# Attention scores of a two-layer token kernel: bfloat16 parts on 96 rows, or fp32 on 32-row groups, four heads at a time

**Trace summary.** How to read it: one execution, slowest core, us unless ns; L and a number is a source line. 1 busy time by engine, 2 the same in 40 slices (tenths; PEclk the granted TensorE clock), 3 DMA queues, 4 the chain that set the end, 5 groups by cost and what they waited for, 6 DMA issues and landing times.

```text
span 2853.6 us, 72037 instructions
## 1 busy us (share of the span) xinstructions
PE 2405.9 (84%) x25654; PEld 1758.4 (62%) x25654; DVE 2210.0 (77%) x5279; ACT 1551.3 (54%) x2689; POOL 703.4 (25%) x777
## 2 busy tenths in 40 slices
PE   3788888888888888888888888888888888888886
PEld 2456666666666666666666666666666666666665
DVE  6578788788788788788788788788788788787764
ACT  0456556556556556555556555555555555555643
POOL 1222222222222222222222222222222222222220
PEclk9799999999999999999999999999999999999998
DMA  7322322322322322322322322322321321331000
GB/s 155 72 45 63 72 48 59 72 49 58 72 52 56 72 54 53 72 56 51 72 58 50 72 61 47 72 62 45 72 66 41 72 67 42 71 69 41 4 6 7
DMA packets 204417, 166.18 MB, mean 58 GB/s; under 512 B 18006, under 2 KB 204366, under 8 KB 204366
## 3 DMA queue, kind: packets, MB, share of 16 engines
q1 hardware_dynamic: 204366, 165.49, 26.0%
HBM read 155.81 MB, written 9.63 MB: 58 GB/s over the span
## 4 chain that ended last, share of the span: by engine, by line
DVE 52%; PE 38%; issue 9%; DVEq 1%; ACT 1%; POOL 0%; ACTq 0%; POOLq 0%
DVE smax L1037 8%; PE psum L587 7%; PE psum L693 7%; PE psum L641 6%; DVE split L882 6%; DVE split L880 5%; PE psum L624 4%; DVE x L1002 4%; PE psum L696 3%; PE psum L609 3%; DVE normed L897 2%; DVE heads L888 2%; DVE qk_rest L871 2%; PE psum L722 2%; DVE nt L907 2%
## 5 line engine op out<-in xcount | busy, mean ns | idle before, releaser
L587 PE MATMUL psum<-ident,split 98*128 98x98 bf16 x6144 | 436.7, 234 | 262.5 <-DVE heads L888 243.9
L453 ACT ACTIVATE probs<-psum 98x784 f32<-98x784 f32 x768 | 609.4, 839 | 55.9 <-PE psum L609 51.1
L609 PE MATMUL psum<-heads 128*98 128x196 bf16 x4608 | 576.4, 255 | 42.7 <-ACT probs L453 26.4
L587 PEld LDWEIGHTS psum<-ident,split 98*128 98x128 bf16 x6144 | 392.2, 114 | 323.6 <-DVE heads L888 257.2
L436 POOL TENSOR_TENSOR split<-qk_rest,split 98x384 bf16<-98x384 f32 x256 | 235.1, 938 | 1394.6 <-DVE split L873 1394.6
L609 PEld LDWEIGHTS psum<-heads 128*98 128x98 bf16 x4608 | 398.3, 125 | 219.7 <-issue 122.6
L465 ACT COPY heads<-psum 128x784 bf16<-128x784 bf16 x384 | 315.7, 822 | 313.3 <-PE psum L587 313.3
L888 DVE COPY heads<-psum 128x784 bf16<-128x784 bf16 x384 | 216.5, 564 | 254.2 <-PE psum L587 240.0
L1037 DVE TENSOR_REDUCE smax<-psum 98x4 f32<-98x784 f32 x384 | 360.8, 968 | 30.1 <-PE psum L609 29.8
L624 PE MATMUL psum<-probs,values 128*32 128x196 f32 x6144 | 350.5, 348 | 1.1 <-ACT probs L453 1.1
L693 PE MATMUL psum<-w_two,x2T 96*98 96x384 f32 (+3 forms) x1024 | 303.3, 418 | 0.3 <-DVE smax L1037 0.3
(11 more groups left out here) (146 smaller groups left out, 3646.9 us busy)
## 6 DMA issues: line engine op xcount, KB each, us to landing
x_rows<-in_x_dram SPq DMA_DIRECT2D x768, 196.0 KB, 4.1
out_dram<-result SPq DMA_DIRECT2D x64, 147.0 KB
heads<-n_L_attn_qkv_weight_dram SPq DMA_DIRECT2D x1, 432.0 KB, 4.3
heads<-in_L_ffn_W_qkv_dram SPq DMA_DIRECT2D x1, 432.0 KB, 5.9
nat_b<-in_L_ffn_B_lora_dram SPq DMA_DIRECT2D x6, 48.0 KB, 4.0
nat_proj<-_L_attn_proj_weight_dram SPq DMA_DIRECT2D x1, 144.0 KB, 4.5
nat_proj<-in_L_ffn_W_proj_dram SPq DMA_DIRECT2D x1, 144.0 KB, 4.6
nat_a<-in_L_ffn_A_dram SPq DMA_DIRECT2D x1, 96.0 KB, 6.0
```

The costliest lines, as they stand in the source:

```text
L453: nc.scalar.activation(probs[k][0:HALF, g % 2, 2 * (p % 2):2 * (p % 2) + 2, :], src, ACT.Exp, scale=SCALE).then_inc(exped[k], 1)
L587: mm = nc.tensor.transpose(to[:, at:at + HALF], split[k][:, 1 - a, s, 2 * u + h, :], ident16[0:HALF, 0:HALF])
L609: mm = nc.tensor.matmul(bank(S0 + 2 * (p % 2) + h)[0:HALF, s * TOK:s * TOK + TOK], hd[:, lhs, s * HALF:s * HALF + HALF], hd[:, 1 - lhs, :] ...
```

**Starting point.**

| | before |
|---|---|
| median of three runs | 2858.14 us |
| the profiled execution | 2855.29 us, its span 2853.6 us |
| TensorE busy | 2405.9 us, 84% |
| TensorE weight loads | 1758.4 us, 62% |
| VectorE busy | 2210.0 us, 77% |
| ScalarE busy | 1551.3 us, 54% |
| GpSimd busy | 703.4 us, 25% |
| chain that ended last | DVE 52%, PE 38%, issue 9% |

**Computes.**

```python
pooled = x.reshape(B, 12, 14, 16, 14, 16).sum(axis=(3, 5))
h = einsum('bcij,ce->bije', pooled, cw).reshape(64, 196, 192)
# first attention, 12 heads of 16; layer norm of q and k per head
q, k, v = split(layernorm(h) @ qkv1.T)
h = h + softmax(layernorm(q) * 0.25 @ layernorm(k).T) @ v @ proj1.T
# second attention; qkv = x @ W.T + b + top-2-of-8 LoRA experts
q, k, v = split(qkv2(layernorm(h)))
out = h + softmax(q @ k.T * 0.25) @ v @ proj2.T + b
```

**Change tried.** The bfloat16 parts go, with their splitting, repeating and casting. q and k stay in fp32, each head padded to 32 columns, so that one turn of 128 columns places four heads in four groups of 32 partitions. The scores are fp32 products over 16 rows (17 with the row of the maximum) of one group; the four heads of a quad write four banks, and one exponential or one maximum reads all four. The negated maximum is written straight into the padded q, which is turned again. VectorE makes all copies of turned heads, and the orders are new.

```diff
 ORDER["pe"]:
-2t0 5a0 5a1 2t1 2t2 5a2 5a3 2t3 2t4 1p0 2t5 1p1 4t0 4t1 5e0 5a4 5a5 4t2 4t3 2a0 5e1 2a1 5g 2a2 4t4 4t5 2a3
-2e0 2a4 5n 2a5 4b0 3x 4b1 2e1 4b2 3g 5m 2g 4b3 4b4 5o 3d 4b5 2n 3q0 0s 3v0 4u0 4u1 3q1 2m 3v1 0p 4u2 2o
+1p0 1p1 2t0 2t1 5a0 2t2 4t0 5a1 4t1 4t2 5e0 2a0 5a2 5e1 4b0 5g 2a1 5n 3x 0s 4b1 3g
+2e0 5m 2a2 2e1 4b2 2g 3d 5o 4u0 4u1 3q0 3v0 2n 3q1 3v1 2m 0p 2o
 ORDER["act"]:
+1p0 1p1 5a0 5a1 2a0 5a2 5g 2a1 3x 5m 3g 2a2 2g 3d 4u0 4u1 3q0 3v0 3q1 3v1 2m
 ORDER["vec"]:
+2t0 2t1 2t2 4t0 4t1 4t2 1s 1f 4b0 3l 5n 0r 4b1 3g 4b2 5o 2n 0p 2o
 ORDER["pool"]:
-2r 2v 5r 5v 4r 4v 1h 1y 3x 3y
+2r 2v 5r 5v 4r 4v 1h 3x
...
-                act.wait_ge(scored[k], PAIRS * b + p + 1)
+                act.wait_ge(scored[k], QUADS * b + g + 1)
...
+                src = bank(S0, 4)[0:HALF].rearrange("p (n c) -> p n c", n=4)[:, :, 0:2 * TOK]
+                nc.scalar.activation(probs[k][0:HALF, g % 2], src, ACT.Exp, scale=SCALE).then_inc(exped[k], 1)
...
+            def turn_heads(k, i, b, g):
...
+                n = (g + k) % 2
+                t_banks[n].take(pe, i, [(qk_placed[k], QUADS, g + 1, (2, 4)[k])])
+                for a in range(2):
+                    for s in range(2):
+                        at = a * TOK + s * HALF
+                        mm = nc.tensor.transpose(bank(T0 + n)[:, at:at + HALF],
+                                                 qk_pad[k][:, a, s, 4 * g:4 * g + 4].rearrange("p h r -> p (h r)"),
+                                                 ident[0:HALF, 0:HALF])
+                mm.then_inc(turned[k], 1)
...
+            def quad_scores(i, g, still, moving, depth, done, read, stage):
+
+                for pair in s_pairs:
+                    pair.take(pe, i, [(read, QUADS, g + 1, stage)])
+                for s in range(2):
+                    for h in range(4):
+                        r = 32 * h
+                        mm = nc.tensor.matmul(bank(S0 + h)[0:HALF, s * TOK:s * TOK + TOK],
+                                              still[r:r + depth, s * HALF:s * HALF + HALF], moving[r:r + depth],
                                               start=True, stop=True)
                 mm.then_inc(done, 1)
...
+                    pe.wait_ge(max_taken, QUADS * b + 2 + n)
+                    t_banks[n].take(pe, i, [(max_placed, 2, n + 1, 4)])
+                    for g in ((0, 1), (2,))[n]:
                         for s in range(2):
...
+            def place_heads(k, b, g):
+                dve.wait_ge(turned[k], QUADS * b + g + 1)
...
+                nc.vector.tensor_copy(qkT[k][:, g], bank(T0 + (g + k) % 2)[:, 0:2 * TOK].rearrange("p (a t) -> p a t", a=2)
+                                      ).then_inc(qk_placed[k], 1)
...
-            def split_qk(k, b):
...
-            def repeat_parts(k, b):
...
+                    dve.wait_ge(max_scored, QUADS * b + n + 1)
+                    src = bank(S0, 4)[0:HALF].rearrange("p (n c) -> p n c", n=4)[:, :, 0:2 * TOK]
+                    nc.vector.tensor_reduce(qk_pad[1][:, 0, :, 4 * n:4 * n + 4, HD].rearrange("p s h -> p h s"),
+                                            src.rearrange("p n (s t) -> p n s t", s=2), X, ALU.max, negate=True
+                                            ).then_inc(max_taken, 1)
```

More of the change, by code:

```diff
@@ L27 @@
 PAIRS, QUADS = HEADS // 2, HEADS // 4
-PARTS = 8
-Q_PART = (0, 1, 2, 0, 1, 0)
-K_PART = (0, 1, 0, 1, 0, 2)
 POOL_SLOTS = ((0, 0), (12, 1), (32, 2), (64, 0), (76, 1), (96, 0))
@@ L38 @@
 RSQRT_GUESS = 0x5F3759DF
-ACT_COPIES = (0, 2, 4)
 ORDER = {
     "pe": """
-2t0 5a0 5a1 2t1 2t2 5a2 5a3 2t3 2t4 1p0 2t5 1p1 4t0 4t1 5e0 5a4 5a5 4t2 4t3 2a0 5e1 2a1 5g 2a2 4t4 4t5 2a3
-2e0 2a4 5n 2a5 4b0 3x 4b1 2e1 4b2 3g 5m 2g 4b3 4b4 5o 3d 4b5 2n 3q0 0s 3v0 4u0 4u1 3q1 2m 3v1 0p 4u2 2o
+1p0 1p1 2t0 2t1 5a0 2t2 4t0 5a1 4t1 4t2 5e0 2a0 5a2 5e1 4b0 5g 2a1 5n 3x 0s 4b1 3g
+2e0 5m 2a2 2e1 4b2 2g 3d 5o 4u0 4u1 3q0 3v0 2n 3q1 3v1 2m 0p 2o
 """.split(),
     "act": """
-2t0 5a0 5a1 2t2 5a2 5a3 2t4 1p0 1p1 4t0 5a4 5a5 4t2 2a0 2a1 5g 2a2 4t4 2a3 2a4 2a5 3x 3g 5m 2g 3d 1c 3q0 3v0
-4u0 4u1 3q1 2m 3v1 3c 4u2
+1p0 1p1 5a0 5a1 2a0 5a2 5g 2a1 3x 5m 3g 2a2 2g 3d 4u0 4u1 3q0 3v0 3q1 3v1 2m
 """.split(),
     "vec": """
-2t1 2t3 2t5 4t1 1s 4t3 1f 4t5 3l 5n 4b0 4b1 4b2 3g 4b3 4b4 4b5 5o 4k 2n 0r 1w 1z 0p 3w 2o 3z
+2t0 2t1 2t2 4t0 4t1 4t2 1s 1f 4b0 3l 5n 0r 4b1 3g 4b2 5o 2n 0p 2o
 """.split(),
     "pool": """
-2r 2v 5r 5v 4r 4v 1h 1y 3x 3y
+2r 2v 5r 5v 4r 4v 1h 3x
 """.split(),
@@ L125, in build @@
         ident = sb("ident", [128, 128])
-        ident16 = sb("ident16", [128, 128], BF16)
         part_sel = sb("part_sel", [ROWS, 2, 32])
@@ L155, in build @@
         pooled = sb("pooled", [128, TOK], BF16)
[L158 to L165, removed]
+        qk_flat = sb("qk_flat", [HALF, 2, 2, EMBED])
+        qk_pad = [sb(f"qk_pad{k}", [HALF, 2, 2, HEADS, 32]) for k in range(2)]
+        qkT = [sb(f"qkT{k}", [128, QUADS, 2, TOK]) for k in range(2)]
+        qT_max = sb("qT_max", [128, QUADS, TOK])
+        nat_qkv, nat_qkv2 = (sb(f"nat_qkv{n}", [96, 6, EMBED])[:] for n in range(2))
         values = [sb(f"values{k}", [128, 2, HEADS, 32]) for k in range(2)]
@@ L209, in build @@
         downT = sb("downT", [LORA, TOK])
-        smax = sb("smax", [HALF, HEADS, 2])
-        smax_rest = sb("smax_rest", [HALF, 2, HEADS])
-        max_parts = sb("max_parts", [HALF, 2, HEADS, 32], BF16)
         result = sb("result", [HALF, 2, EMBED])
@@ L237, in build @@
         scaled = sem("scaled")
[L238 to L242, removed]
         turned = [sem(f"turned{k}") for k in range(2)]
@@ L266, in build @@
         max_scored = sem("max_scored")
-        max_parts_ready = sem("max_parts_ready")
         max_turned = sem("max_turned")
@@ L270, in build @@
         stored = sem("stored")
-        heads_act = [sem(f"heads_act{k}") for k in range(2)]
-        heads_vec = [sem(f"heads_vec{k}") for k in range(2)]
+        qk_placed = [sem(f"qk_placed{k}") for k in range(2)]
         exped = [sem(f"exped{k}") for k in range(2)]
@@ L288, in build @@
         three_steps = Chain(sem("three_steps"), 6)
-        four_steps = Chain(sem("four_steps"), 3)
         five_steps = Chain(sem("five_steps"), 1)
@@ L298, in build @@
         block = ctx.enter_context(nc.Block())
[L300 to L310, removed]
         def iterations(eng, order, steps, banks=()):
@@ L427, in steps @@
                     gp.wait_ge(qk1_copied, 2 * b + 2)
[L428 to L437, removed]
+                    gp.wait_ge(turned[0], QUADS * b)
+                    nc.gpsimd.tensor_tensor(
+                        qk_pad[0][:].rearrange("p a s h r -> p (a s h) r")[:, :, 0:HD],
+                        qk_flat[:].rearrange("p a s (h d) -> p (a s h) d", d=HD),
+                        rs1[:, 0:LN1].unsqueeze(2).to_broadcast([HALF, 4 * HEADS, HD]), ALU.mult).then_inc(scaled, 1)
             gp.wait_ge(zeroed, 1)
@@ L445, in _, with exps @@
         def _(act):
-            def exps(k, b, p):
-                act.wait_ge(scored[k], PAIRS * b + p + 1)
-                g = p // 2
+            def exps(k, b, g):
+                act.wait_ge(scored[k], QUADS * b + g + 1)
                 if g >= 2:
                     act.wait_ge(gathered[k], QUADS * b + g - 1)
-                src = bank(S0 + 2 * (p % 2), 2)[0:HALF].rearrange("p (n c) -> p n c", n=2)[:, :, 0:2 * TOK]
-                nc.scalar.activation(probs[k][0:HALF, g % 2, 2 * (p % 2):2 * (p % 2) + 2, :], src,
-                                     ACT.Exp, scale=SCALE).then_inc(exped[k], 1)
+                src = bank(S0, 4)[0:HALF].rearrange("p (n c) -> p n c", n=4)[:, :, 0:2 * TOK]
+                nc.scalar.activation(probs[k][0:HALF, g % 2], src, ACT.Exp, scale=SCALE).then_inc(exped[k], 1)
             def copy_attended(k, b):
@@ L460, in copy_attended @@
                 nc.scalar.copy(attended[k][:, 2, :], bank(A1)[:, 0:TOK]).then_inc(attended_ready[k], 1)
[L462 to L466, removed]
             def steps(name, i, b, odd):
@@ L476, in steps @@
                     act.wait_ge(first_proj, 2 * b + n + 1)
-                    act.wait_ge(rest_ready[0], b)
-                    nc.scalar.copy(qk_flat[0][:, :, n], qk_bank).then_inc(qk1_copied, 1)
+                    act.wait_ge(scaled, b)
+                    nc.scalar.copy(qk_flat[:, :, n], qk_bank).then_inc(qk1_copied, 1)
                     nc.scalar.activation(qk_sq[:, :, n], qk_bank, ACT.Square).then_inc(squared, 1)
@@ L494, in steps @@
                     act.wait_ge(second_qk_done, 2 * b + n + 1)
-                    act.wait_ge(rest_ready[1], b)
-                    nc.scalar.copy(qk_flat[1][:, :, n], qk_bank).then_inc(qk2_copied, 1)
+                    act.wait_ge(max_turned, 2 * b)
+                    nc.scalar.copy(qk_pad[1][:, :, n, :, 0:HD], qk_bank.rearrange("p a (h d) -> p a h d", d=HD)
+                                   ).then_inc(qk2_copied, 1)
                 if part == "v":
@@ L500, in steps @@
```

(106 more changed lines are left out.)

**Estimate beforehand.** The four score banks, as one unit, were to bound a batch beside TensorE's 32 us: 25 us of rounds plus 10 of projections, 36 with imperfect filling against 42.5, so 416 us off 2858; predicted 2430 us, range 2230 to 2650.

**Effect.** Run time went up by 30.6%.

The changed kernel takes 3731.89 us, median of four runs (3728.94 to 3738.00), against 2857.56 us before, median of four as well (2856.81 to 2858.46): a ratio of 1.3062, 95% interval 1.304 to 1.3085. It is 874 us slower, 13.7 us for each of 64 images. The profiled execution took 3731.88 us, its span is 3729.9 us, and the mean granted clock of TensorE fell from 0.931 to 0.673 of full speed.

A forecast was written before the change was run, and what follows sets the result against it.

The forecast's parts named there:

- The forecast's own sum: Whole kernel: 36 us a batch against some 42.5, so 64 x 6.5 = 416 us off 2858; predicted 2430 us.
- VectorE leaves the critical path: VectorE, busy 34.48 of 43 us before, loses copies of bfloat16 parts and falls to an estimated 22 to 24 us.
- TensorE's own work of 32 us a batch: On TensorE, fp32 turns save 3.8 us and scores take 8.2 instead of 9.0, leaving about 32 us a batch.
- Row groups overlap: Score products in different row groups overlap as line 624's column groups do, 57 ns each: 144 instructions in 8.2 us.
- The strongest way in which the time was to end slower: Row groups run serially, unit scores cost 1.5-2 us, readers' time stays unfilled: 45 us a batch, about 3020 us; slower 0.07.
- The rounds of the score banks: Four score banks as one unit, scores then one reader: six rounds of 2.7 and three of 3.0 make 25 us.
- The 10 us for projections through the same banks: Projections through the four score banks add about 10 us a batch to the rounds' 25, making 35 us.
- Imperfect filling of 1 us a batch: The score banks' 35 us a batch become 36 with imperfect filling, against some 42.5 before the change.

**Why the prediction was wrong.**

**The direction and the time: wrong.** Predicted were 2430 us, range 2230 to 2650, with 0.91 for faster; measured were 3731.89 us. (The forecast's own sum, 2858 less 416, gives 2442.)

**The main cause: TensorE's clock, which the sum took as given.** The step that failed is that TensorE needs about 32 us a batch: all its terms were taken from rows near full speed, as if the new work left the clock where it was. The clock fell from 0.931 to 0.673 of full speed, and TensorE's busy time rose from 36.8 to 46.3 us a batch, 9.5 of the 13.7 us that a batch lost; the rest is waiting. The clock falls behind an idle stretch in both kernels; what keeps it low afterwards is score products on few of the array's rows. With the score products taken over 128 rows in bfloat16, and the order of steps, the four-bank units and their readers kept, the kernel took 3241.3 us at a clock of 0.873: 491 of the 874 us went, of which shorter units account for about 46. With only zeros added, 32 rows in place of 16 in six of the nine score units of a batch, it took 3566.1 us at 0.77. Products on 96 rows put into the waits, pure extra work, brought 3189.3 us at 0.969, and the same products on 16 rows 4449.5 us at 0.628. So the rows are shown as a cause. That they are the only one is not shown. The fp32 turns and the products with the values stayed in all these kernels, also in the one at 0.969, so these two do not keep it low by themselves. What the chip watches is not shown.

**VectorE leaves the critical path: right in size.** VectorE's work fell from 2210 to 1468 us, about 23 us a batch, where 22 to 24 us had been estimated. It came back into the chain as the one whose maximum is late.

**TensorE's own work of 32 us a batch: right near the full clock.** In the kernel with 96-row products in the waits a batch took 47.7 us (42.5 plus the 332 us over 64 that it is slower than before) and TensorE was busy 90.1% of it, 43.0 us; less the extra products, 711.1/64 = 11.1 us, that is 31.9 us at a clock of 0.969.

**Row groups overlap: right.** A score unit of four heads, 16 instructions, took 0.85 us at the full clock, 53 ns each, where 57 had been taken from the products with the values. At the same clock eight instructions of the fp32 output projection, 192 columns on 96 rows, took 1.38 us, 172 ns each, so about three score instructions ran at once. The strongest way in which the time was to end slower had two parts. The first, row groups one after another, did not happen; a unit took 1.57 us only where the clock was at its lower level. The second, readers' time that TensorE's other work doesn't fill, did happen (below); the two together had been given 45 us a batch, and 56.2 were measured. The Trainium skill, "TensorE: Matmul & The Clock Gate", Part 3 (row/col tiling), says that small products in different row groups run at once; the trace agrees, with 53 against 172 ns.

**The rounds of the score banks: right in size.** An exponential of 1568 columns took 1.478 us and a maximum 1.790 us, where 1.5 and 1.8 had been estimated. Two units, of which the second waited only for the exponential, started 2.61 us apart at the full clock, where a round had been put at 2.7. The 10 us for projections through the same banks had no row; in the trace after, 13.4 us passed from the first of them to the next score unit (1533.34 to 1546.70 us), with other TensorE work among them.

**Imperfect filling of 1 us a batch: wrong, the second cause.** The forecast had TensorE work lying under the time in which the exponential or the maximum reads the score banks, 36 us a batch against 35 for the banks. In the kernel with the clock largely back (scores over 128 rows) TensorE was idle 264 of 1000 us, 12.8 us of a 48.5 us batch, against 5.7 us before. Four waits make most of it, in a batch: the first maximum, held back by the layer norm on VectorE, 4.5 us; the exponentials 3.9 us; ScalarE's copies of the first projections ahead of the first unit 2.4 us; the second layer norm 1.1 us. The order puts the long dense products (1531 to 1543 us in the trace after) behind the units, where no reader needs cover. Together with a clock that is not quite back, this is why that kernel stays 13% slower than before. Handing the four heads of a unit over as two pairs of banks gained 183 us, and taking the first maximum earlier lost 95 us, because the wait went to the second layer norm.

**How the two act on each other.** At the lower clock TensorE's work covers more of the readers' time, so the changed kernel itself shows only 9.9 us of idle a batch; a clock that is mended brings the waits out again. The two losses can't simply be added, and how the waits divide between the four-bank unit and the new order is open: the unit was halved alone, but the former order of steps was not tried with it.

The Trainium skill, "TensorE: Matmul & The Clock Gate", Part 1, says that the clock gate follows how busy TensorE has been recently, and advises against idle gaps. The falls behind idle stretches agree with it, as at 1547 us behind a wait of 2.48 us. Taken as busy time alone it does not agree with this case: with 16-row products in the waits TensorE was busy 948.52 of 1000 us and had a clock of 0.62. The measurement decides.

**What to carry to other kernels.**

When a change makes TensorE's products smaller in rows, or moves its idle time, price the clock as well as the instructions: read the granted clock of the stretch, and ask whether the new work will hold it. Here, on the same kernel, products on 96 and on 16 rows in the waits made the difference between 3189 and 4449 us. A group of unchanged instructions that got slower is the quickest sign of it in a profile after the change. Before one unit takes all the banks, lay TensorE's other work under its reader in the order itself, step by step; a sum of busy times does not show the waits.

**What was not expected of the hardware.**

- 28 useless products a batch, 11.1 us of work, made a kernel 543 us faster (3731.9 to 3189.3 us), by a clock of 0.969 in place of 0.673.
- The same products on 16 rows in place of 96 gave 4449.5 us, with TensorE busy 95% of the steady time and a clock of 0.62.
- Rows of zeros had an effect: 32 rows in place of 16, in six of nine units, went with a clock of 0.77 in place of 0.673.
